# Sums of squares with tokens on partitions, and second-stage attention dealt out evenly over the steps

**Trace summary.** One profiled execution on the slowest core, in us unless ns is written; L12 is line 12 of the kernel. 1 busy time (PEld: TensorE's weight loads), 2 busy tenths in 40 slices (PEclk: granted clock), 3 DMA queues, 4 the chain that ended last, 5 costly groups with the idle time before them and its releaser, 6 DMA issues.

```text
span 2255.2 us, 56353 instructions; the slowest of 8 cores (2245.7 to 2255.2 us)
## 1 busy us (share of the span) xinstructions
PE 2117.0 (94%) x21250; PEld 1304.3 (58%) x21250; DVE 1258.4 (56%) x2229; ACT 1330.6 (59%) x1372; POOL 352.6 (16%) x574
## 2 busy tenths in 40 slices
PE   5999989999989888999999999999999999999998
PEld 2555555555555556566656656656565565656665
DVE  2466666788777446555645644545344343434654
ACT  1577777778777774344454465565756667676111
POOL 3222122322222220110110110110101010000110
PEclk9999999999999998999999999999999999999999
DMA  9246464545444523232212313212021221212221
GB/s 155 63 138 172 141 171 143 145 118 144 128 129 122 159 96 126 73 95 97 90 60 97 101 49 97 87 63 97 25 95 43 85 76 58 72 52 77 84 67 55
DMA packets 97320, 222.24 MB, mean 99 GB/s; under 512 B 26016, under 2 KB 48928, under 8 KB 96544
## 3 DMA queue, kind: packets, MB, share of 16 engines
q1 hardware_dynamic: 90240, 201.85, 28.3%
q0 software_dynamic: 6816, 16.78, 4.6%
HBM read 199.71 MB, written 35.67 MB: 104 GB/s over the span
## 4 chain that ended last, share of the span: by engine, by line
PE 78%; ACT 7%; issue 6%; DVE 6%; DMA 2%; DVEq 0%; POOL 0%; ACTq 0%; POOLq 0%; SPq 0%
PE mm L870 19%; PE mm L894 18%; PE sc L787 11%; PE pv L811 10%; PE mm L726 8%; ACT pb L1226 6%; PE mm L843 5%; PE mm L739 4%; PE mm L751 2%; DVE kt L926 1%; DVE vs L960 1%; PE mm L829 1%; PE mm L856 1%; DMA xT<-xt 1%; ACT L1226 1%
## 5 line engine op out<-in xcount | busy, mean ns | idle before, releaser
L1226 ACT ACTIVATE pb<-sc,bias 128x1024 bf16<-128x1024 f32 (+1 forms) x1088 | 1141.8, 1088 | 471.0 <-PE sc L787 457.4
L894 PE MATMUL mm<-wdn,hT 128*128 128x512 fp8e4 x2048 | 485.0, 380 | 0.0
L870 PE MATMUL mm<-xnT,wup 128*128 128x256 bf16 x4096 | 456.1, 273 | 5.0 <-issue 2.1
L870 PEld LDWEIGHTS mm<-xnT,wup 128*128 128x128 fp8e4 x4096 | 398.4, 98 | 55.8 <-issue 9.0
L811 PEld LDWEIGHTS pv<-vs,pb 128*128 128x128 bf16 x8428 | 351.8, 98 | 125.1 <-issue 6.1
L811 PE MATMUL pv<-vs,pb 128*128 128x65 bf16 x8428 | 384.5, 194 | 1.9 <-DVE atto L1039 0.9
L1237 ACT ACTIVATE hT<-mm 128x512 bf16<-128x512 f32 x256 | 152.9, 597 | 346.8 <-PE mm L870 346.6
L894 PEld LDWEIGHTS mm<-wdn,hT 128*128 128x128 bf16 x2048 | 183.8, 98 | 247.6 <-issue 62.9
L726 PE MATMUL mm<-xT,wq 128*128 128x512 bf16 x1024 | 296.0, 388 | 15.5 <-DMA xT<-xt 15.5
L787 PE MATMUL sc<-qt,kt 64*128 64x512 bf16 (+3 forms) x1152 | 210.0, 370 | 0.6 <-ACT pb L1226 0.5
L787 PE MATMUL sc<-qs,kt 64*128 64x512 bf16 (+3 forms) x1144 | 174.0, 365 | 32.6 <-ACT pb L1226 31.9
(11 more groups left out here) (76 smaller groups left out, 1306.0 us busy)
## 6 DMA issues: line engine op xcount, KB each, us to landing
wup<-wup_s SPq DMA_DIRECT2D x128, 512.0 KB, 3.9
wr<-w_up SPq DMA_DIRECT2D x64, 512.0 KB, 4.2
wr<-w_down SPq DMA_DIRECT2D x64, 512.0 KB, 3.9
yb<-x SPq DMA_DIRECT2D x32, 512.0 KB, 3.4
out<-yb SPq DMA_DIRECT2D x32, 512.0 KB, 2.7
xT<-xt POOLq DMA_DIRECT2D x16, 512.0 KB, 35.9
wq<-w_qkv POOLq DMA_DIRECT2D x24, 256.0 KB, 7.8
att_s<-ast SPq DMA_DIRECT2D x32, 128.0 KB, 3.0
```

Of the source, the lines that this page charges most:

```text
L870: ins = e.matmul(mm[k][:, 256 * b:256 * b + 256], wup8[:, (2 * g + b) % 16, ch, :], xnT[:, ch, :], start=(ch == 0), stop=(ch == 7))
L894: ins = e.matmul(mm[k][:], hT[:, fb, 128 * (i % 2):128 * (i % 2) + 128], wdn8[:, fb, 512 * h:512 * h + 512], start=(fb == 0), stop=(fb == ...
L1226: e.activation(pb[:, u % NPB, :, off:512], sc[u % 2][:, :, off:512], AF.Exp, bias=bias[:, col:col + 1], scale=0.125).then_inc(exp_done, 1)
```

**Starting point.**

| | before |
|---|---|
| median of 3 runs | 2256.27 us (lowest 2255.81 us) |
| profiled execution, its own time | 2256.72 us |
| its span on the slowest core | 2255.2 us |
| spans of the 8 cores | 2245.7 to 2255.2 us |
| mean granted TensorE clock | 0.993 to 0.996 |
| TensorE busy | 2117.0 us (94%) |
| ScalarE busy | 1330.6 us (59%) |
| VectorE busy | 1258.4 us (56%) |
| GpSimd busy | 352.6 us (16%) |

**Reference program.**

```python
def reference(x, w_qkv, w_out, w_up, w_down):         # x: (8, 4096, 1024)
    q, k, v = split_heads(x @ w_qkv)                   # 16 heads of 64
    a = softmax(causal(q @ k.T / 8)) @ v
    x = layernorm(x + a @ w_out)
    def ternary_linear(x, w):                          # w (f, d)
        alpha = mean(abs(w))
        w_t = sign(w) * (abs(w) > 0.5 * alpha)
        return (x / (rms(x) + 1e-8)) @ w_t.T
    h = gelu(ternary_linear(x, w_up))                  # 1024 -> 4096
    return layernorm(x + ternary_linear(h, w_down))    # 4096 -> 1024
```

**Modification.** The sums of squares of k and q of a chunk are now made by one row `norm`: the squares are the stationary operand, 128 tokens at a time, so that the tokens come out on the partitions (8 matmuls of 2 columns). The row `bound` spreads the maxima with 4 matmuls of 128 columns, and one VectorE reduction takes them. A pair and chunk take two work banks for this in place of three, at other distances behind the q matmuls. In the second stage the units of chunks 1 to 7 are in one queue and are dealt to the steps 2 to 15 in proportion to the filler of each step, ahead of the tokens of that step; all attention outputs, also those of the second stage, go to DRAM and come back chunk by chunk.

```diff
@@ Plan.build: qkv, norm, bound
             yield from gemm("k", p, c)
             ...
             give("k", p, c)
-            work.defer(6, lambda: norm(p, c, "k"))
             yield 2 * MM512
             yield from gemm("q", p, c)
             ...
             give("q", p, c)
-            work.defer(6, lambda: norm(p, c, "q"))
+            work.defer(7, lambda: norm(p, c))
...
-        def norm(p, c, w):
...
-            take("norm", w, p, c)
-            put("norm", w, p, c)
-            give("norm", w, p, c)
-            norm_of[w] = ("norm", w, p, c)
-            if w == "q":
-                work.defer(4, lambda: bound(p, c, i))
+        def norm(p, c):
+            take("norm", p, c)
+            put("norm", p, c)
+            give("norm", p, c)
+            normed_last[0] = (p, c)
+            work.defer(4, lambda: bound(p, c))
@@ Plan.build: attention outputs
             if js[-1] == 4 * c + 2:
                 put("att_out", p, c)
+                outs[c] += 1
+                load_att()
+        def load_att():
+            c = next_att[0]
+            if c < NCH and outs[c] == NP and next_att[1] == c:
+                put("load_att", c)
+                next_att[0] += 1
@@ Plan.build: second stage
+        todo = deque(u for c in range(1, NCH)
+                     for u in self.att_units(SECOND, c))
+        filler = [0.0, 0.0] + [
+            32 * MM512 + 16 * MM128 + (s % 2 == 0) * 32 * MM128
+            + (s > 2) * (60 + 128 * MM512) for s in range(2, 16)]
+        share = len(todo) / sum(filler)
+        owed = 0.0
...
-                c = s // 2
-                units = self.att_units(SECOND, c)
-                m = len(units) // 2
-                units = units[:m] if s % 2 == 0 else units[m:]
-                pace = total / len(units)
+                owed += share * filler[s]
+                count = 2 * round(owed / 2) if s < 15 else len(todo)
+                owed -= count
+                units = [todo.popleft() for _ in range(count)]
+                pace = filler[s] / len(units)
@@ TensorE
                 elif kind == "norm":
-                    e.matmul(mm[k][:], blk[:], sqb[:, 0 if which == "k" else 1],
-                             start=True, stop=True).then_inc(filled[k], 1)
+                    for v in range(8):
+                        ins = e.matmul(
+                            mm[k][:, 2 * v:2 * v + 2],
+                            sqb[:, v // 4,
+                                128 * (v % 4):128 * (v % 4) + 128],
+                            bass.AP(blk, 0, [[128, 128], [64, 2]]),
+                            start=True, stop=True)
+                    ins.then_inc(filled[k], 1)
                 elif kind == "bound":
-                    e.matmul(mm[k][:, 0:1], o64[:], nrb[:, i, 0:1], start=True,
-                             stop=True).then_inc(filled[k], 1)
+                    for v in range(4):
+                        ins = e.matmul(
+                            mm[k][:, 128 * v:128 * v + 128],
+                            bass.AP((kx, qx)[v // 2], 2 * col + v % 2,
+                                    [[128, 128], [0, 128]]),
+                            idn[:], start=True, stop=True)
+                    ins.then_inc(filled[k], 1)
@@ VectorE: norm and bound
-                    e.reduce_max(nrm[:, i, j:j + 1], mm[k][:], axis=AX.X
-                                 ).then_inc(emptied[k], 1)
...
+                    e.reduce_max(knew[:, c % 2], kq[:, 0], axis=AX.X
+                                 ).then_inc(dve_link, 1)
+                    e.reduce_max(qx[:, col], kq[:, 1], axis=AX.X
+                                 ).then_inc(emptied[k], 1)
...
+                        e.tensor_max(kx[:, col], kx[:, col - 1],
+                                     knew[:, c % 2]).then_inc(kx_done, 1)
...
-                    e.tensor_copy(nrm[:, i, 2:3], mm[k][:, 0:1]
-                                  ).then_inc(emptied[k], 1)
+                    e.reduce_max(m[:, 0:4],
+                                 mm[k][:].rearrange("p (v n) -> p v n", n=128),
+                                 axis=AX.X).then_inc(emptied[k], 1)
+                    w.wait_ge(emptied[k], n)
+                    e.tensor_mul(m[:, 4:6], m[:, 0:2], m[:, 2:4]
+                                 ).then_inc(prod_done, 1)
@@ VectorE: att_out (all pairs by way of ast, formerly p < G1 alone)
-                        dst = bass.AP(atto, 128 * p, [[4 * D, 128], [64, 2],
-                                                      [D, 4], [1, 64]])
+                    a = n_att[p, c] - 1
+                    if a >= 2:
+                        w.wait_ge(*turn(ast_out, a - 2))
+                    dst = bass.AP(ast, 512 * (a % 2),
+                                  [[1024, 128], [64, 2], [128, 4], [1, 64]])
@@ DMA queue: load_att
-                    for p in range(G1):
-                        w.wait_ge(*turn(ast_out, n_ast[p, c]))
+                    for p in range(NP):
+                        w.wait_ge(*turn(ast_out, n_att[p, c] - 1))
...
-                        atto[:, :, 0:128 * G1],
+                        atto[:],
```

More of the change, by code:

```diff
@@ L164, in build @@
         seen = set()
-        norm_slot = {}
-        norm_of = {}
+        normed_last = [None]
         slot_end, pair_end = {}, {}
@@ L193, in qkv @@
             yield from gemm("k", p, c)
-            self.prior["sq", "k", p, c] = norm_of.get("k")
+            self.prior["sq", "k", p, c] = normed_last[0]
             put("k_out", p, c)
@@ L198, in qkv @@
             give("k", p, c)
-            work.defer(6, lambda: norm(p, c, "k"))
             yield 2 * MM512
             yield from gemm("q", p, c)
-            self.prior["sq", "q", p, c] = norm_of.get("q")
+            self.prior["sq", "q", p, c] = normed_last[0]
             self.prior["qt", p, c] = pair_end.get(p - 2)
@@ L221, in qkv, with bound @@
                 free_x(c)
-        def norm(p, c, w):
-            n = W_ORDER.index(p)
-            i = 2 * (c % 2) + n if n < 2 else (n * NCH + c) % 4
-            self.prior["norm", p, c] = (i, norm_slot.get(i))
-            take("norm", w, p, c)
-            put("norm", w, p, c)
-            give("norm", w, p, c)
-            norm_of[w] = ("norm", w, p, c)
-            if w == "q":
-                work.defer(4, lambda: bound(p, c, i))
-        def bound(p, c, i):
+        def norm(p, c):
[4 more added lines that the diff above has]
+            work.defer(4, lambda: bound(p, c))
+        def bound(p, c):
             take("bound", p, c)
@@ L237, in bound @@
             give("bound", p, c)
-            norm_slot[i] = (p, c)
             seen.add(("bias", p, c))
@@ L255, in emit_pv @@
                 put("att_out", p, c)
+                outs[c] += 1
+                load_att()
+        outs, next_att = [0] * NCH, [0, 0]
+        def load_att():
[3 more added lines that the diff above has]
+                next_att[0] += 1
         def drain(lag, more):
@@ L338, in build @@
                     work.step()
-                put("load_att", 0)
                 for m in range(4, NQS):
@@ L376, in tile @@
                 put("trans", c, tt)
-                if tt == 3 and c + 1 < NCH:
-                    put("load_att", c + 1)
+                if tt == 3:
+                    next_att[1] += 1
+                    load_att()
                 put("trans_out", c, tt)
@@ L446, in down @@
             work.defer(4, normed)
+        todo = deque(u for c in range(1, NCH)
[5 more added lines that the diff above has]
+        owed = 0.0
         for s in range(2, 19):
-            gens, late, total = [], [], 0.0
+            gens, late = [], []
             half = s - 2
@@ L454, in build @@
                 trans = att_trans(half // 2)
-                total += 32 * MM128
             if 0 <= prev < 16:
                 gens.append(woven(down(2 * prev), 3, sums(prev), *trans))
-                total += 60 + 64 * MM512
             else:
@@ L462, in build @@
                 gens += [proj(2 * half), proj(2 * half + 1)]
-                total += 32 * MM512
                 trans = [xn_trans(2 * half), xn_trans(2 * half + 1)]
-                total += 16 * MM128
             else:
@@ L469, in build @@
                 gens.append(woven(down(2 * prev + 1), 5, *trans))
-                total += 64 * MM512
             else:
@@ L482, in build @@
                 for n in range(0, len(units), 2):
[L483 to L486, removed]
+                    for p, c, js in units[n:n + 2]:
+                        emit_sc(p, c, js)
+                        if js == (4 * c + 2,):
+                            load_q(4 * c + SECOND.index(p) + NQS)
                     work.pull(pace * len(units[n:n + 2]))
@@ L524, in build_program @@
     out_h = nc.dram_tensor("out", [S, D], F32, kind="ExternalOutput")
-    att_h = nc.dram_tensor("att_s", [S, 128 * G1], BF16)
+    att_h = nc.dram_tensor("att_s", [S, D], BF16)
     q_h = nc.dram_tensor("q_s", [G2, 128, S], BF16)
@@ L539, in build_program @@
```

(127 more changed lines are left out.)

**Effect.** Faster: a run takes 3.9% less time than it did.

| | before | after |
|---|---|---|
| median | 2256.21 us | 2166.99 us |
| shortest run | 2255.81 us | 2166.30 us |
| profiled execution, span on the slowest core | 2255.2 us | 2165.8 us |
| TensorE busy | 2117.0 us (94%) | 2092.6 us (97%) |

The ratio after/before is 0.961 (95% interval 0.959 to 0.963): 89 us, 3.9%, are gone. Readings of before and after are from core 7 of each where nothing else is said.

What follows compares the result with a forecast made beforehand. TensorE was taken to set the time, busy 2117 of 2255 us. Counting 45 us (of about 65) from the first stage and some 20 us from the second gave 2192 us, range 2160 to 2228.

Steps and rivals of the forecast that it cites:

- The waits: First stage: TensorE's 66 us of waits for banks before the norm matmuls become about 16.
- The first stage's sum: First stage, to about 850 us: shorter waits and cheaper norm matmuls sum to about 65 us, of which 45 counted.
- The new matmuls: First stage: 512 two-column and 256 128-column matmuls take 35 us, perhaps 43, in place of 59 us.
- VectorE's shorter queue: First stage: VectorE loses half of its long reductions for the norms; no size given.
- The second stage: Second stage: even dealing, about 40 units a step, saves some 20 us, with TensorE waiting 32.9 us for exponentials.
- The stores and loads through DRAM lie off the path: Attention outputs through DRAM: a step or more of slack, so off the path.
- The other side: Tiny matmuls at twice their price (+24 us), later bias and in-order store waits: about 2250 us, not faster; within 2% 0.21.

**Why the prediction was right, and where its sum was off.**

It said 2192 us (2160 to 2228), from 45 us in the first stage and 20 us in the second; 2167 us were measured. The main cause is the one it named: TensorE stopped at work banks that had just been freed, and the change makes it stop less often and later: its waits there fell from 66.2 to 9.1 us. The first stage, up to the first output projection, fell from 850.2 to 780.2 us. Taken apart on the chip (first stage of core 7, and TensorE's waits ahead of the sums of squares and the bounds):

| | sums 6 pieces behind | sums 7 pieces behind |
|---|---|---|
| three bank uses, old matmuls | 850.2 us, 66.2 us of waits | 795.9 us, 16.9 us |
| two bank uses, new matmuls | 818.2 us, 39.6 us | 780.2 us, 9.1 us |

- **The waits (66 to 16 us).** Right, and better: 9.1 us. (By its own figures, 23 us for the dropped use and 0.4 us for each of some 60 other waits, about 20 should have been left.) The larger lever is the one that looks like a detail of the diff, the 7 in place of the 6. Alone it gives 54 of the 70 us; the dropped bank use with the new matmuls and VectorE's lighter queue gives 32 without it; no run takes those three apart. Together they give less than the sum, since both remove the same waits.
- **The first stage's sum (65 us, of which 45 were counted).** This is the step that was off: the cut to 45 had no row behind it, and 70 us came. The terms inside it were off too, but against each other. The new matmuls were priced at 43 us and take 57.7 (22.5 for the 512 of two columns, 44 ns each as priced; 35.2 for the 256 of 128 columns, 137 ns each), against 59.2 for the old ones, so they save 1.5 us and not 16. Counted from each row's start to the start of the next instruction, which begins before the row's end, it is about 29 us against 33; the saving is small either way. Unpriced was what a stop costs beyond its idle time: TensorE's busy time fell by 21 us, and with the distance alone changed, the same matmuls in both kernels, by 11.7. Some 8 of the 21 us and 5 of the 11.7 are the clock (estimates): at a granted clock of 0.50 TensorE ran for 20.3 us of the first stage before, 10.2 with the distance alone changed and 3.4 after. The rest fits the ends of the matmuls ahead of the stops, which no run shows by themselves. So it is partly luck that the uncut 65 came so near to 70. The Trainium skill, *TensorE: Matmul & The Clock Gate*, section "Step-by-step: what each phase is for", says that a matmul by itself cannot hide its drain, which the next one of a stream covers; the trace agrees: a one-column matmul lasts 164 ns, two-column ones in a row take 44 ns each.
- **VectorE's shorter queue**, named without a number, is a minor part. With reductions added that made VectorE busier than before (585 against 553 us) the first stage was still 52 us shorter than before; by what that extra work cost, the 34 us taken away are worth some 9 us (an estimate).
- **The second stage (20 us).** Right: 22 us. The waits for exponentials fell from 32.9 to 12.9 us over the whole kernel, the steps became equally long (86 to 92 us for 73 to 111). The late window from 1800 to 2000 us still idles 7.3 us, not the 2.3 forecast; 4.7 of them are the wait for up weights of the next point.
- **"The stores and loads through DRAM lie off the path".** True of this kernel, but not for the reason given, slack of a step or more in the transfer. With the detour kept and the units dealt chunk by chunk, the kernel took 2245 us, against 2192 with the outputs written straight to SBUF: the load of a chunk waited in the in-order DMA queue for its last store to land, ahead of the up weights, for which TensorE then waited 45 us. With that load moved behind the up weights it took 2197 us. Dealing ahead does two things, then: it evens out the exponentials, and it lets most chunks be complete in the middle of a step, where no up weights stand behind their load. The queue still waits for a store to land ahead of seven of the eight loads, 21.0 us in all. The last chunk is complete only when the up matmuls behind its last step have begun, and there the old trouble remains: its last store leaves at 1967.4 us, its load at 1971.5, the up weights at 1971.9, and TensorE waits 4.7 us for them, its longest wait for up weights. The Trainium skill, *DMA: Bandwidth & Descriptors*, section "Anatomy of one DMA — SWDGE (gpsimd) path", has the rule, there beside transfers that GpSimd issues: a wait on a semaphore is made by the issuing sequencer, before the transfer is dispatched. The waits of the queue here, which SyncE issues, agree: in the kernel that took 2245 us, 8 waits for that store, 32.5 us in all.
- **The other side (about 2250 us)** did not come: the tiny matmuls kept to their price, and ScalarE waited no longer for the bias than before (33.1 us against 38.2). The waits on the stores, its other condition, cost little with the even dealing.

**What to carry to other kernels.**

Where two engines hand a few buffers back and forth in program order, look at the distance between freeing a buffer and taking it before making the work cheaper: one filler piece of 0.4 us was worth 54 us here, by changing one figure. Price a stop by more than the idle time that is booked to it: the matmul ahead of it ends uncovered, and after a long one the clock can be halved. A transfer that waits for another in an in-order queue is as slow as what stands behind it is urgent; put it where nothing is.

**What the runs showed of the hardware.**

After TensorE had stood still for 5.0 us, waiting for weights, the granted clock was 0.54 and then 0.50 of full speed (1.2 in place of 2.4 GHz) for the next 3.4 us, and 0.97 after that; up to the wait it had been 1.00. At half speed those 3.4 us do the work of 1.7 (an estimate), so that one long wait cost a third more than its length. The kernel with chunk-wise dealing had seven waits for weights of 4.7 to 7.9 us; it lost 53 us against the kernel that writes the outputs straight to SBUF, by 42 us more of such waits (45.0 against 2.9 us).

Shorter waits did the same. In the first stage of the kernel before, six waits of 1.7 to 3.3 us at the work banks each had a stretch at 0.50 behind them, 20.3 us in all on core 7 (3.4 to 20.3 us on the eight cores), or some 10 us of lost work (an estimate). After the change 3.4 us were left (6.8 on one core). The mean granted clock hides this: it reads 0.99 for the first stage before and 1.00 after.
